# Expert slots in two levels, with softplus and decay sums moved into the expert loop

## What was changed

The position of a token in an expert is no longer compared for all slots. The mask is turned by 8 small products into running counts per expert and tile; a small table finds, for each slot, the tile that holds it, and 8 products fetch that tile's row of counts, in which a comparison and a sum find the token. Softplus leaves the routing block: its polynomial (ten terms, another series than before, without the reciprocal) runs on VectorE in four slices, in half steps between the experts 0 to 15. The decay sums, their copies and the splitting into three bf16 parts run on TensorE, ScalarE and VectorE between experts 4 and 29, and their stores follow the last weight load on SP's queue. An expert's weights lie in one array and come by one DMA; there are 12 buffers instead of 3, filled from the start of the routing block. Four `ye` buffers replace two.

```diff
+    NB, NX, NY = 12, 8, 4
...
             @block.sync
             def _(sp):
+                for e in range(NB):
+                    sp.dma_start(wexp[e][:, :], w_expert[e]).then_inc(w_in[e], 16)
...
-                nc.vector.reciprocal(t3[:, :], t1[:, :]).then_inc(recip, 1)
...
-                for t in range(NT):
-                    if t >= 2:
-                        dve.wait_ge(hot_used, t - 1)
-                    nc.vector.tensor_tensor(hot[t % 2][:, :, :], posb[:, t, :].unsqueeze(1).to_broadcast([P, CAP, E]),
-                                            place[:, :, :], ALU.is_equal).then_inc(pos_ok, 1)
...
+                for k in range(NK):
+                    nc.vector.tensor_scalar(past[:, k, :], cfree[:, :], excl[:, k:k + 1], None, ALU.is_ge).then_inc(past_ok, 1)
+                for k in range(NK):
+                    dve.wait_ge(past_ok, k + 1)
+                    nc.vector.scalar_tensor_tensor(here[:, k, :], cfree[:, :], incl9[:, k:k + 1], past[:, k, :],
+                                                   ALU.is_lt, ALU.mult).then_inc(here_ok, 1)
...
+                for k in range(NK):
+                    dve.wait_ge(rank_mm, k + 1)
+                    nc.vector.tensor_tensor(under[:, EK * k:EK * k + EK, :], RB[k % 5][:, :].rearrange("p (j q) -> p j q", j=EK),
+                                            rank[:, EK * k:EK * k + EK].unsqueeze(2).to_broadcast([P, EK, P]), ALU.is_le).then_inc(under_ok, 1)
+                dve.wait_ge(under_ok, NK)
+                link(nc.vector.tensor_reduce(nth[:, :], under[:, :, :], AX.X, ALU.add))
...
             @block.tensor
             def _(pe):
...
-                    for e in range(E):
-                        mm = nc.tensor.matmul(tab[:, 4 * e:4 * e + 3], hot[t % 2][:, :, e], ids[:, t, :],
-                                              start=False, stop=(t == NT - 1), skip_group_check=True)
...
+                for k in range(NK):
+                    mm = nc.tensor.matmul(pre[k // 4][:, (k % 4) * P:(k % 4) * P + P], maskb[:, EK * k:EK * k + EK, :].rearrange("p e t -> p (e t)"),
+                                          upto[:, :], start=True, stop=True)
...
+                for k in range(NK):
+                    nc.tensor.matmul(RB[k % 5][:, :], here[:, k, :], ranks[:, k, :, :].rearrange("p j q -> p (j q)"),
+                                     start=True, stop=True).then_inc(rank_mm, 1)
...
             @block.sync
             def _(sp):
+                for e in range(NB, E):
+                    sp.wait_ge(dn_mm, e - NB + 1)
+                    sp.dma_start(wexp[e % NB][:, :], w_expert[e]).then_inc(w_in[e % NB], 16)
+                sp.wait_ge(grp_exp, KINDS)
+                sp.dma_start(grp_dram.rearrange("g p c -> p g c"), grp[:, :, :]).then_inc(b_store, 16)
+                for q in range(NROW):
+                    sp.wait_ge(row_third, q + 1)
+                    sp.dma_start(acs_dram[:, :, q // 4, (q % 4) * 512:(q % 4) * 512 + 512], split[q % NSP][:, :, :]).then_inc(acs_store[q % NSP], 16)
...
             @block.scalar
             def _(act):
...
+                def first(q):
+                    act.wait_ge(sum_mm, NSUM + q + 1)
+                    if q >= NSP:
+                        act.wait_ge(acs_store[q % NSP], 16 * (q // NSP))
...
+                    if e == ROW0:
+                        act.wait_ge(sum_ok, NSUM)
+                        for kind in range(1, 1 + KINDS):
+                            part = grp[:, :, kind * GW:(kind + 1) * GW]
+                            nc.scalar.activation(part, part, ACT.Exp).then_inc(grp_exp, 1)
...
             @block.vector
             def _(dve):
...
+                def horner(i, ks):
+                    u, a = t2[:, PW * i:PW * (i + 1)], t1[:, PW * i:PW * (i + 1)]
+                    for k in ks:
+                        link(nc.vector.scalar_tensor_tensor(a, a, LOG1P[k], u, ALU.add, ALU.mult))
...
                 for e in range(E):
                     if e + 1 < E:
                         gate(e + 1)
+                    if e < 16:
+                        softplus(e // 4, 2 * (e % 4))
...
                     dve.wait_ge(dn_mm, e + 1)
                     dve.wait_ge(gathered[e % NX], 16 * (e // NX + 1))
-                    if e >= 2:
-                        dve.wait_ge(scattered[(e - 2) % NB], 16 * ((e - 2) // NB + 1))
-                    nc.vector.tensor_scalar(ye[e % 2][:, :], Y2[e % 2][:, :], xg[e % NX][:, HID + e:HID + e + 1], None, ALU.mult).then_inc(ye_ok, 1)
+                    if e >= NY:
+                        dve.wait_ge(scattered[e % NY], 16 * (e // NY))
+                    nc.vector.tensor_scalar(ye[e % NY][:, :], Y2[e % 2][:, :], xg[e % NX][:, HID + e:HID + e + 1], None, ALU.mult).then_inc(ye_ok, 1)
+                    if e < 16:
+                        softplus(e // 4, 2 * (e % 4) + 1)
```

More of the change, by code:

```diff
@@ L489, in stage_b_c_d @@
         coef = sb("coef", [P, NT, E])
[L490 to L499, removed]
@@ L500, in stage_b_c_d @@
-        spare = sb("spare", [P, 1])
+        maskb = sb("maskb", [P, E, NT], BF16)
+        upto = sb("upto", [P, P], BF16)
+        within = sb("within", [P, P])
+        blk = sb("blk", [P, EK])
+        tot9, incl9 = sb("tot9", [P, NK + 1]), sb("incl9", [P, NK + 1])
+        excl = sb("excl", [P, NK])
+        cfree = sb("cfree", [P, CAP])
+        cpart, spare = sb("cpart", [P, 1]), sb("spare", [P, 1])
+        past = sel[:, :, :].rearrange("p t e -> p (t e)")[:, 0:NK * CAP].rearrange("p (k c) -> p k c", k=NK)
@@ L507, in stage_b_c_d @@
[L507 to L513, removed]
+        bank = [ps(f"cs{i}", [P, 512]) for i in range(3)]
@@ L514, in stage_b_c_d @@
+        tab = ps("tab", [P, 512])
+        wexp = [sb(f"wexp{i}", [P, KT * 2 * FI + HID]) for i in range(NB)]
+        wgu = [w[:, 0:KT * 2 * FI].rearrange("p (k f) -> p k f", k=KT) for w in wexp]
+        wdn = [w[:, KT * 2 * FI:] for w in wexp]
+        t1, t2, dA = (sb(n, [P, W]) for n in ("t1", "t2", "dA"))
         grp = sb("grp", [P, GB, GROW])
@@ L516, in stage_b_c_d, with _ @@
         tri, after, ones = (sb(n, [P, P]) for n in ("tri", "after", "ones"))
[L517 to L525, removed]
+        built, set_, c_store, absx, relud, shifted, texp, uexp, aexp, neg_a = (sem(n) for n in (
+            "built", "set_", "c_store", "absx", "relud", "shifted", "texp", "uexp", "aexp", "neg_a"))
+        chain, found, struck, mask_ok, coef_ok, cnt_mm, ranks_ok, tot_ok, incl_mm = (sem(n) for n in (
+            "chain", "found", "struck", "mask_ok", "coef_ok", "cnt_mm", "ranks_ok", "tot_ok", "incl_mm"))
+        past_ok, here_ok, extra_ok, parts_mm, rank_mm, under_ok = (sem(n) for n in (
+            "past_ok", "here_ok", "extra_ok", "parts_mm", "rank_mm", "under_ok"))
+        w_in = [sem(f"w_in{i}") for i in range(NB)]
         V = dtv[:, :, :, :].rearrange("p g t h -> p (g t h)")
-        acs_store = [sem(f"acs_store{i}") for i in range(NSP)]
-        dA = t2
-        dt_all = grp[:, :, 0:GW]
         by_seq = lambda a: a.rearrange("p (g b) c -> p g b c", b=B)
-        NB_ = len(bank)
-        NSUM, NROW = 12, NT // 4
-        T_SUM = 16
+        RB = (tot[0], tot[1], bank[0], bank[1], bank[2])
         with nc.Block() as block:
+            @block.sync
+            def _(sp):
+                for e in range(NB):
+                    sp.dma_start(wexp[e][:, :], w_expert[e]).then_inc(w_in[e], 16)
+                sp.wait_ge(coef_ok, 1)
+                sp.dma_start(xrow_dram[0:TOK, HID:].rearrange("(t p) e -> p t e", p=P), coef[:, :, :]).then_inc(c_store, 16)
+                sp.wait_ge(c_store, 16)
             @block.gpsimd
@@ L551, in _ @@
[L551 to L557, removed]
@@ L565, in _ @@
-                for m in (tri, after, ones):
-                    nc.gpsimd.memset(m[:, :], 1.0).then_inc(tri_set, 1)
-                pool.wait_ge(tri_set, 3)
+                    ins.then_inc(set_, 1)
+                    pool.wait_ge(set_, count[0])
+                link(nc.gpsimd.memset(upto[:, :], 1.0))
+                nc.gpsimd.affine_select(out=upto[:, :], in_=upto[:, :], compare_op=ALU.is_ge, fill=0.0, base=0,
+                                        pattern=[[1, P]], channel_multiplier=-1).then_inc(built, 1)
@@ new lines, in _ @@
+                nc.gpsimd.memset(ranks[:, :, :, :], 0.0).then_inc(built, 1)
+                for m in (tri, after, ones, within, blk):
+                    link(nc.gpsimd.memset(m[:, :], 1.0))
+                link(nc.gpsimd.memset(extra[:, :, :, 2], 1.0))
+                nc.gpsimd.memset(tot9[:, NK:], 1.0).then_inc(built, 1)
+                link(nc.gpsimd.affine_select(out=within[:, :], in_=within[:, :], compare_op=ALU.is_ge, fill=0.0, base=0,
+                                             pattern=[[1, P]], channel_multiplier=-1))
@@ L573, in _ @@
[L573 to L600, removed]
+                                        pattern=[[-1, P]], channel_multiplier=1).then_inc(built, 1)
@@ L602, in _ @@
+                pool.wait_ge(aexp, 1)
```

(200 more changed lines are left out.)

144 lines of the change are left out of this document (68 added, 76 removed).

## What the kernel has to compute

```python
# mixer (state-space layer), 64 heads, chunks
dt = jnp.clip(jax.nn.softplus(dt + dt_bias), DT_MIN, DT_MAX)
A = -jnp.exp(A_log)
A_cs = jnp.cumsum(dt * A, axis=-1)          # decay sums, used as exp(...) of differences
...
# mixture of experts: 32 experts + 32 empty ones, top 8 per token, 128 slots per expert
scores = jax.nn.softmax(logits, axis=-1)
_, topk_idx = jax.lax.top_k(scores + bias[None, :], K)
w = jnp.take_along_axis(scores, topk_idx, axis=-1)
w = w / (w.sum(-1, keepdims=True) + EPS) * SCALE
order = jnp.argsort(flat_ids)
pos = jnp.arange(N) - starts[ids_s]         # slot of a token in its expert
buf = jnp.zeros((E, CAP, H), xf.dtype).at[ids_s, pos].set(x_exp[order], mode='drop')
gu = jnp.einsum('ech,ehf->ecf', buf, w_gate_up)
g, u = jnp.split(gu, 2, axis=-1)
y = jnp.einsum('eci,eih->ech', jax.nn.silu(g) * u, w_down)
```

## Where the time went without the edit

| what | value |
|---|---|
| time, median of 3 runs | 2850.44 us (2849.47 to 2851.28) |
| the profiled execution's own time | 2850.96 us, span 2848.9 us |
| granted TensorE clock, mean of the span | 0.94 |
| busy over the span: PE, DVE, ACT, POOL | 2472.4, 2229.2, 1767.7, 1750.2 us |
| 119 to 213 us (routing up to the one-hot tiles): DVE, POOL, PE busy | 93.06, 79.89, 1.97 us of 94 |
| 213 to 333 us (one-hot tiles): DVE, PE, POOL busy | 91.65, 88.36, 52.33 us of 120 |
| 333 to 452 us (expert loop): POOL, PE, DVE, ACT busy; DMA share | 82.12, 67.13, 22.63, 22.06 us of 119; 0.79 |
| store of `grp` to DRAM, 4352 KB, issue to landing | 14.7 us |

### Profiler output for the unedited kernel

The page is one execution under the profiler, slowest core; times in us unless marked ns, Lnnn a source line. Parts: engine busy times, 40 slices in busy tenths (PEclk is TensorE's granted clock), DMA queues, the critical chain, the costliest instruction groups (busy, mean ns, idle before and its releaser), DMA issues. The chain is left out here.

```text
span 2848.9 us, 65132 instructions
## 1 busy us (share of the span) xinstructions
PE 2472.4 (87%) x22029; PEld 1943.5 (68%) x22029; DVE 2229.2 (78%) x4151; ACT 1767.7 (62%) x3188; POOL 1750.2 (61%) x1484
## 2 busy tenths in 40 slices
PE   4507662999999999999999949999999999999997
PEld 3406652777777777777777737777777777777775
DVE  7798523788888888887888758787878788878887
ACT  2300222777677767777777647776777677767775
POOL 3192673566666666666666626665666666656664
PEclk9755796999999999999999969999999999999999
DMA  5500494400000000000000040000000000000001
GB/s 193 206 7 1 148 214 132 78 11 22 12 23 11 23 12 23 11 22 12 23 11 22 10 173 19 15 19 16 18 15 19 16 19 15 18 16 18 15 18 61
DMA packets 98306, 122.27 MB, mean 43 GB/s; under 512 B 13222, under 2 KB 75344, under 8 KB 97104
## 3 DMA queue, kind: packets, MB, share of 16 engines
q1 hardware_dynamic: 81900, 95.51, 10.5%
q0 software_dynamic: 10256, 13.11, 2.8%
q10 hardware_dynamic: 5780, 9.02, 1.1%
HBM read 83.38 MB, written 42.61 MB: 44 GB/s over the span
## 5 line engine op out<-in xcount | busy, mean ns | idle before, releaser
L1206 POOL TENSOR_TENSOR xdec<-xdt,gr 128x512 f32<-128x512 f32 x258 | 269.4, 1044 | 806.7 <-DVE xdt L1396 806.7
L1389 DVE SCALAR_TENSOR_TENSOR conv<-psX,gr,conv 128x256 f32<-128x256 f32 x1560 | 666.2, 477 | 69.5 <-ACT conv L1283 65.3
L1299 ACT ACTIVATE psSeg<-psSeg 128x512 f32<-128x512 f32 x520 | 302.7, 582 | 483.6 <-PE psSeg L1532 480.3
L1559 PEld LDWEIGHTS psYd<-xdt,dec 128*64 128x64 f32 x8192 | 260.3, 138 | 184.9 <-issue 184.9
L1403 DVE TENSOR_TENSOR dec<-psSeg,CBT_e 128x512 f32<-128x512 f32 x520 | 355.2, 683 | 21.7 <-ACT psSeg L1299 20.9
L1444 DVE TENSOR_TENSOR acc<-acc,psSO 128x256 f32<-128x256 f32 x258 | 108.3, 420 | 307.1 <-PE psSO L1594 307.1
L1223 POOL TENSOR_TENSOR y<-y,zs 128x512 f32<-128x512 f32 x256 | 329.3, 1286 | 20.1
L1220 POOL TENSOR_TENSOR y<-y,xt 128x512 f32<-128x512 f32 x256 | 330.7, 1292 | 0.0
L1559 PE MATMUL psYd<-xdt,dec 128*64 128x64 f32 x8192 | 295.8, 225 | 0.0
L1283 ACT ACTIVATE conv<-psX,gr 128x256 f32<-128x256 f32 x520 | 277.8, 562 | 25.9 <-PE psX L1509 16.8
L1509 PE MATMUL psX<-xn_hi,wx_hi 128*128 128x260 f32 x1048 | 224.7, 296 | 66.6 <-issue 65.3
(11 more groups left out here) (245 smaller groups left out, 5796.7 us busy)
## 6 DMA issues: line engine op xcount, KB each, us to landing
wgu<-in_L_ffn_w_gate_up SPq DMA_DIRECT2D x32, 256.0 KB, 3.0
wst<-in_L_attn_W_in ACTq DMA_DIRECT2D x16, 512.0 KB, 3.7
wst<-in_L_attn_W_out SPq DMA_DIRECT2D x16, 512.0 KB, 3.8
wst<-in_L_attn_W_in SPq DMA_DIRECT2D x16, 512.0 KB, 3.7
gr<-grp_dram SPq DMA_DIRECT2D x18, 272.0 KB, 2.8
grp_dram<-grp SPq DMA_DIRECT2D x1, 4352.0 KB, 14.7
odd_dram<-zrow SPq DMA_DIRECT2D x1, 4224.0 KB, 26.3
segL<-acs_dram SPq DMA_DIRECT2D x264, 12.0 KB
```

Source lines behind the costliest of these rows:

```text
L1206: nc.gpsimd.tensor_tensor(xdec[n % 2][:, :, :], xdt[n % 2][:, :, :], per_head(n, 2), ALU.mult).then_inc(xdec_ok, 1)
L1299: nc.scalar.activation(psSeg[:, :, :], psSeg[:, :, :], ACT.Exp).then_inc(exp_ok, 1)
L1389: nc.vector.scalar_tensor_tensor(cacc[q % 2][:, j, :], x_bank(G, q, j)[:, k:k + SEG], const(q, j, k), cacc[q % 2][:, j, :], ALU.mult, ALU. ...
L1559: mm = nc.tensor.matmul(psYd[t0:t0 + P // 2, h, :], dec[(n // SG) % 2][:, n % SG, h, t0:t0 + P // 2], xdt[n % 2][:, h, :], start=True, sto ...
```

## Timing with the edit

Faster: a run takes 4.8% less time than it did.

The changed kernel takes 2712.27 us (median of 4 runs, 2709.43 to 2714.76) against 2850.23 us before, a ratio of 0.9515 with a 95% interval of 0.9499 to 0.9532: 138 us less. The profiled execution took 2714.76 us, the slowest of the four, with a span of 2713.1 us.

A forecast was written before the change was run, and what follows sets the result against it. The routing block, paced by VectorE, and the expert loop, paced by GpSimd, stand one behind the other, so what they lose the kernel loses. Sum: 2850 - 150 + 8 = 2708 us, range 2693 to 2728.

The forecast's parts named there:

- Routing: Routing block, paced by VectorE: indices ready about 63 us after the block's start instead of 213, minus 150 us.
- The replacement: Routing block, coefficients to indices: eight comparisons, one sum, some 25 short operations and waits for TensorE, estimated at 22 us.
- the stretch beside GpSimd: Routing block: VectorE's operations were stretched beside GpSimd's long tensor work; its leaving was expected to give 20 us back.
- the one-hot tiles 118 us: Routing block: the one-hot tiles go, 118 us, besides the 20 us of position arithmetic ahead of them.
- VectorE stretched beside GpSimd: Routing block: the same 128x2048 product took 6.58 us and then 2.29, a 128x32 one 4.02; 20 us expected back.
- The loop: Expert loop, 120 us before, paced by GpSimd at 3.2 us an expert: 8 us added.
- ScalarE's three exponentials and its waits for row stores: Expert loop: exponentials with table loads at expert 19 and a row store queued behind grp's 14.7 us store; 8 us added.
- Softplus inside the loop: Expert loop: VectorE's new work, about 2 us an expert, fits into GpSimd's pace of 3.2 us.
- Early weights: Expert loop: loading the weights early saves nothing there.
- The scan: Scan after the expert loop: given no term in the forecast sum.
- The way to the other side: Expert loop: 48 softplus operations each stretched some 3.3 us beside GpSimd's DMA work, further 160 us, 2868 us; slower 0.02.

## Afterwards

### Why the prediction came true, and where it was off

Forecast was 2708 us; measured were 2712.27. The main cause is as forecast. The indices that the expert loop waits for are ready 157.5 us sooner (at 174.9 us instead of 332.4): the two-level slots take 16.8 us from the coefficients to the indices, where the one-hot tiles took 138.6, and the rest comes from the reciprocal and from GpSimd's work, which left the block. The expert loop gave back 14.4 us and the scan 7.3. That the total came within 4.3 us is in part luck: the routing block was 7.5 us better than forecast, the loop 6.4 and the scan 7.3 us worse.

- **Routing, forecast -150, measured -157.5.** The forecast took VectorE as what sets the block's pace and added up what leaves VectorE and what comes. The replacement was put at 22 us and took 16.8; the stretch beside GpSimd was put at 20 us and was 23. What failed is how the sum was made up. It gave the one-hot tiles 118 us and read them as the price of the slot method. With softplus and the decay sums moved away and the tiles kept, the 32 tiles took 74 us (VectorE 72.10 us, and the last products), and the kernel 2771.3 us. In the kernel before, the decay sums stood between TensorE's one-hot products and GpSimd's tensor work slowed VectorE, and both were counted in the 118. Its trace gives the shares: the 32 one-hot comparisons took 88.7 us instead of 71.8, and VectorE waited 25.5 us for TensorE's products between them, against 0.3.
- **A second chain that the prediction did not name.** The splitting of the decay sums on GpSimd ran to 332 us in the kernel before, as long as the slots did. With the new slots alone the kernel took 2800.7 us: indices at 232.4 us, experts at 283.1, behind the last split. Alone the new slots bring 47 us, the move of softplus and decay sums brings 76, both together 138. That is 15 us more than the sum of the two, but no proof that they help each other by as much: in the kernel with the new slots alone the clamp, softplus's last step, stood behind the indices, and GpSimd waited 14.7 us for it. What is shown is that the slots alone end behind GpSimd's chain and so bring only part of their gain.
- **VectorE stretched beside GpSimd.** The forecast read a product of 128x2048 at 6.58 us and a 128x32 operation at 4.02 us as stretched. In the changed kernel they took 2.29 and 0.18 us. In the trace of the kernel before, the engine that starts second is the one that is stretched. Two products of GpSimd from its timeline:

```profile
179.29 4.49 POOL L579 TENSOR_TENSOR t<-t 128x2048 f32<-128x2048 f32 x1
...
185.85 6.64 POOL L579 TENSOR_TENSOR t<-t 128x2048 f32<-128x2048 f32 x1
```

The 128x32 operation started at 179.80 us, behind the first of them, and ended with it at 183.8. A product of VectorE that started at 185.84 us, just ahead of the second, took its 2.29 us unstretched, and GpSimd's product took 6.64 us instead of 4.49. With the new slots but GpSimd's softplus kept, the 128x32 operation took 4.01 us again and eight comparisons 13.39 us instead of 1.65; a sum over 2048 elements (TENSOR_REDUCE) took 2.29 us beside GpSimd and 2.29 without. The Trainium skill, SBUF — State Buffer, section "Who interferes with whom", says that VectorE's copies, casts and tensor_scalar operations in a two-port mode take the port pair that GpSimd uses, "whoever issues first gets the shared pair for the whole instruction", that tensor_tensor with both inputs in SBUF meets GpSimd's reads, and that tensor_reduce never does on trn2. The trace agrees on all three kinds.
- **The loop, forecast +8, measured +14.4.** The two causes named, ScalarE's three exponentials and its waits for row stores, are both there, but the sum was too small and the softplus work in the loop was put at nothing (below). In the stretch from the 19th scatter on, which grew by 11.7 us, the row buffers cost 8.2: with eight of them instead of four it took 42.0 us instead of 50.2, and the whole loop 126.3 instead of 135.5. The other 3.5 us stay. In them lie a wait for `ye` behind the exponentials (2.76 us) and a wait for a scatter's landing beside the 4352 KB store of `grp` (2.75 us). The forecast blamed the row store's place behind the 14.7 us store of grp. But only the first of the four waits (2.66 us) is for a row store that was issued, at 265.6 us, while the store of grp still ran (until 267.0); it took 4.2 us to land. Each later one comes from a ring of waits that feeds itself. The code lets a row's store start one expert before its buffer is wanted again. VectorE's last part of a row ended at 272.0 us, its store was issued at 272.06 and took 2.7 us, ScalarE's copy started at 274.84, then came its silu (275.80), VectorE's gate (the product with the silu's result, 276.11) and the next last part (276.31): 4.95 us around, where GpSimd needs 3.2.
- **Softplus inside the loop, forecast free, measured 3.4 us.** VectorE's load of 2 us an expert did fit, but GpSimd's DMA instructions became longer beside it (scatters 1.66 us on average instead of 1.59, gathers 1.03 instead of 0.98; over the 32 of each 3.9 us, all of it between the first scatter and the 17th). With the new slots alone, where no softplus runs in the loop, they took 1.59 and 0.98 us.
- **Early weights, forecast nothing, measured 3.7 us.** Loaded at the loop's start, twelve weight blocks delayed the first gather's landing by 3.3 us, and the loop took 139.3 us instead of 135.5. Over the old kernel the gain before the loop's first scatter was only 1.1 us; there three experts' weights were loaded ahead of it and not twelve, which may be why, but no run tests it.
- **The scan, forecast unchanged, measured +7.3 us.** Its instructions are the same. Two microseconds lie at its start, where the first loads landed later (first convolution 24.7 us after the first load, 22.7 before). The rest goes with the granted clock, below, and belongs in part to this execution: it was the slowest of four (2709.43 to 2714.76 us).
- **The way to the other side** (48 softplus operations stretched to 4 us each) did not come: 36 of them took 0.69 us each in the loop and the others 0.42 to 0.68. There it was GpSimd that waited.

### What to carry to other kernels

A long stretch in which one engine is busy is not always the price of its algorithm: look for what slows it from beside or stands between its operations on another engine, and ask which second chain ends at the same time. Work moved from such a stretch into a loop paced by another engine cost little here as long as each moved piece was short (3.4 us for the softplus of the whole kernel); a buffer ring that was one turn too tight cost more (8.2 us for eight rows). Count a ring's period (store, copy, activation, gate) against the loop's pace before setting its depth.

### What the runs showed of the hardware

The scan's length differed by 12.9 us between kernels that do the same work in it: 2395.4 us (before), 2402.7 (changed), 2393.8 (new slots alone), 2392.9 (softplus and decay sums moved, one-hot tiles kept), 2405.5 (changed, with eight row buffers), 2392.6 (changed, with the twelve weight loads at the loop's start). It goes with short drops of TensorE's granted clock. Windows of the changed kernel's scan (us, busy per engine, then the granted clock):

```profile
424.00:644.10 220.10, 214.52 (x1938) 166.88 (x1936) 184.59 (x354) 160.57 (x288) 144.72 (x128) 1.00 0.05 15
644.20:650.90 6.70, 4.58 (x41) 2.91 (x42) 4.07 (x9) 3.07 (x7) 0.00 (x0) 0.65 0.01 4
651.00:930.80 279.80, 273.46 (x2450) 213.38 (x2449) 230.70 (x444) 202.28 (x363) 185.29 (x164) 1.00 0.06 17
930.90:937.60 6.70, 5.44 (x46) 3.71 (x45) 5.39 (x11) 2.79 (x7) 0.88 (x1) 0.65 0.03 6
```

TensorE ran at 2.4 GHz and was 97% busy over the long windows, and it fell to 1.2 GHz for a part of the short ones. Just ahead of each of the three drops of the first pass it stood still for a moment. The clock fell at about 646.3, 932.9 and 1219.2 us; the pauses of TensorE ahead of these drops, 1.87, 1.64 and 1.79 us long, ended at 644.9, 930.6 and 1216.8. The pause is not enough by itself: the kernel before has pauses of 1.77, 1.83 and 1.69 us in its first pass and no drop there. The kernels with the two longest scans had 23.9 us at the lower clock inside the two passes, the other four 6.8 to 10.2 us. Since the kernel with the late weight loads differs from the changed one only ahead of its first experts and has only 6.8 us of them, they are unlikely to belong to a step of the change; what decides whether a pause is followed by a drop was not found.
